# An attention loop of 32 pipelined steps: the order of two exponentials and the reciprocal, a constant row by matmul, scaling in pieces, and a second buffer for turned tiles

## The chip, the cores and the metric

The kernel runs on the 8 cores of one Trainium2 chip. Each core computes one of the 8 batch elements alone, with its own copy of the weights; the cores exchange nothing. The metric is the device time of the slowest core in microseconds (us).

## The reference, cut to what matters

For each batch element x is 2048 x 1024. The first half is a windowed attention with 16 heads of 64 columns, added to x; the second half is a feed-forward part whose result is turned into spike counts and added again.

```python
# attention, on xn = layernorm(x)
g = xn @ Wg.T + bg ; v = xn @ Wv.T + bv              # per head: 64 columns
corr = (mask * cosine(g_i, g_j) + 1) / 2             # mask: i-128 <= j <= i
fitness_i = 1 / (denom_i * sum_i(1/denom_i)),  denom_i = mean_j(corr) + 0.5
attn = softmax_j(corr * fitness_i, inside the mask)
x = x + (attn @ v) @ Wo.T + bo
# feed-forward, on layernorm(x)
h = relu(xn @ W_fc.T) ** 2 ; y = h @ W_proj.T
x = x + (number of spikes of a 5-step integrator driven by y) / 5
```

The softmax is computed as an exponential of the scores, multiplied by a band mask of ones and zeros, a sum by a matmul with ones, and a multiplication of the weighted values by the reciprocal of that sum. The reciprocal is exp(-ln(sum)), two activations on ScalarE. The constant part of each score drops out of the softmax. The bias of the values passes through the softmax unchanged, so that (bv @ Wo.T + bo) is one constant row that is added to every token.

## The kernel before, in words

The program is written out by hand, one instruction stream for each engine, with semaphores between them. PE, ACT, DVE, POOL and SP below are TensorE, ScalarE, VectorE, GpSimd and SyncE. It has three stages.

Stage 1, the projections. Loop over 16 tiles of 128 tokens: layernorm, turning by TensorE, the matmuls for g (L433) and v (L462), the normalised and the divided copy of g, turned (L413) into the large bf16 tensor `R1`. The last value tile, number 15, is computed in the last turn of this loop. Then come a reduction that gives `scale2`, and two things that stand between the stages: the constant row, 16 matmuls of `bvrep` with `wo_sb` (L482) that DVE adds to `bo` in `cvec` (L705), and the multiplication of the first copy of g by `scale2` in place, 8 DVE instructions of 128x2048 (L708). Scores wait for the piece that they read.

Stage 2, the attention loop, steps d = 0 to 39. Steps 0 to 31 each do two units u = 2d and 2d+1 (a unit is a pair of heads over 256 queries). Other work lags behind the units in the same steps: step d does the output projection of chunk d-5 (8 matmuls, L592, "O" below; a chunk is 128 tokens by 512 columns, so two chunks make a token tile), the residual of chunk d-6 on DVE (L732), and, for token tile tt, the statistics at step 7+2tt (L753, L756), 1/std (L806, L809) and the normalised copy `x2n` (L762) at step 8+2tt, the turning of `x2n` by PE into `psT1` and its copy by ACT into `xt2` (L892) at step 9+2tt. SP stores `x2` and `xt2` to memory and loads the residual input `xr` for tile tt+2 when both chunks of tile tt are done. There are two buffers of `xr` and of `x2`, and one of `xt2`. From step 32 on there are no units, and each step does two of the 128 blocks of the first feed-forward matmul (L550) instead.

Inside a step the order on each engine is fixed:

- PE: O(d), score(2d+2), turning (odd steps from 9), score(2d+3), the ones matmuls of step d into bank 5, the value matmuls of step d into bank 4. `psT1` is the same PSUM bank as the one that odd chunks of O use.
- ACT: exponential of unit 2d (L863), ln (L877, into `lnd`) and exp (L881, into `rec`) for step d-1, 1/std, exponential of unit 2d+1, copy to `xt2`.
- DVE: mask of unit 2d (L713), residual chunk, `pvT` of step d-1 (bank 4 times `rec`, L741), mask of unit 2d+1, statistics or `x2n`.
- POOL: adds `cvec` to each `xr` tile (L402) once it has landed; DVE's residual waits for that. POOL also issues the loads of the feed-forward weights, which cast f32 to bf16 on the way: 4 MB (bf16) at the end of stage 1, then 3 MB after the value matmuls of step 11 (L391), 3 MB after step 19 (L395, L382), 3 MB after step 27 (L382), and the last 3 MB after the last O.

Stage 3, the feed-forward matmuls (L550, L574) in four blocks of 512 tokens, with squares and spike counts on DVE.

Of the kernel before, what the change touches and what calls it, by code (L numbers as in the profile page):

```python
# [17 lines left out]
LV = 3  # L18
# [32 lines left out]
def build_core():  # L51
# [12 lines left out]
    onesb = nc.dram_tensor("onesb", [128, 64], BF16, kind="ExternalInput")  # L64
    band = nc.dram_tensor("band", [128, 1024], BF16, kind="ExternalInput")
# [37 lines left out]
    o = 4864  # L103
# [3 lines left out]
    frb = [at(f"frb{i}", o + 2 * KB * i, 512, F32) for i in range(3)]  # L107
# [43 lines left out]
    lnd = at("lnd", w, 512, F32)  # L151
    rec = at("rec", w + 2 * KB, 512, F32)
    x2n = at("x2n", w + 4 * KB, 1024, BF16)
    xt2 = at("xt2", w + 6 * KB, 1024, BF16)
# [37 lines left out]
    s_O, s_xb, s_x2 = sem("O"), sem("xb"), sem("x2")  # L192
# [3 lines left out]
    s_t2, s_xt2, s_xst = sem("t2"), sem("xt2"), sem("xst")  # L196
# [88 lines left out]
    def sync_program(sp):  # L285
# [17 lines left out]
        def load_xT2(b):  # L303
            sp.wait_ge(s_xst, 16 * 4 * (b + 1))
# [19 lines left out]
        for tt in range(NT):  # L324
# [5 lines left out]
            if tt >= 1:  # L330
                sp.wait_ge(s_xt2, tt)
                sp.dma_start(out=xtd[tt - 1, :, :], in_=xt2[:]).then_inc(s_xst, 16)
# [3 lines left out]
        sp.dma_start(out=xtd[NT - 1, :, :], in_=xt2[:]).then_inc(s_xst, 16)  # L336
# [20 lines left out]
    def gpsimd_program(gp):  # L357
# [28 lines left out]
        gp.wait_ge(s_cv, 2)  # L386
        for tt in range(NT):
            if tt == 4:
                gp.wait_ge(s_PV, 12)
                for k in range(4, 7):  # L390
                    gp.dma_start(out=wfcB[:, 4096 * (k - 4):4096 * (k - 3)],  # L391
                                 in_=wfcT[128 * k:128 * (k + 1), :]).then_inc(s_wfc, 16)
            if tt == 8:
                gp.wait_ge(s_PV, 20)
                gp.dma_start(out=wfcB[:, 4096 * 3:4096 * 4], in_=wfcT[128 * 7:128 * 8, :]  # L395
                             ).then_inc(s_wfc, 16)
                load_wproj(wpA, 0, 8, s_wp[0])
            if tt == 12:
                gp.wait_ge(s_PV, 28)
                load_wproj(wpB, 8, 20, s_wp[1])  # L400
            gp.wait_ge(s_xr[tt % 2], 16 * (tt // 2 + 1))
            gp.tensor_tensor(xr[tt % 2][:], xr[tt % 2][:], cvec[:], ALU.add).then_inc(s_xb, 1)  # L402
# [5 lines left out]
    def tensor_program(te):  # L408
# [13 lines left out]

        turn_x(0)
        for t in range(NT + LV):
# [29 lines left out]
            if t >= LV:  # L454
                v = t - LV
                if v > 0:
                    te.wait_ge(s_vev, v)
                for nh in range(2):
                    if v == 0:
                        te.wait_ge(s_wv[nh], 16)  # L460
                    for k in range(NC):
                        mm = te.matmul(bank(4 + nh), xnT[v % 5][:, 128 * k:128 * k + 128],  # L462
                                       wv_sb[:, 1024 * k + 512 * nh:1024 * k + 512 * nh + 512],
                                       start=(k == 0), stop=(k == NC - 1))
                mm.then_inc(s_V, 1)
# [9 lines left out]


        te.wait_ge(s_bvr, 1)
        te.wait_ge(s_wo, 16)
        te.wait_ge(s_g, 2 * NT)
        for nh in range(2):  # L480
            for c in range(NC):
                mm = te.matmul(bank(2 + nh), bvrep[:, 128 * c:128 * c + 128],  # L482
                               wo_sb[:, 1024 * c + 512 * nh:1024 * c + 512 * nh + 512],
                               start=(c == 0), stop=(c == NC - 1))
            mm.then_inc(s_cm, 1)

        def score(u):
            g, p = u // 8, u % 8
            qa, b0 = 2 * g, SB[u % 2]
            if u < 8:  # L490
                te.wait_ge(s_scl, p + 1)
            if u == 0:
                te.wait_ge(s_hT, len(HT))
            if u == 1:
                te.wait_ge(s_cv, 2)
# [84 lines left out]
        score(1)  # L580
# [369 lines left out]
```

## Time and profile before

| | us |
|---|---|
| median of 3 runs | 856.11 (855.87 to 857.42) |
| the profiled execution | 853.91 |
| its span, slowest core (core 2) | 852.9 |
| spans of the other cores | 832.1 to 850.7 |
| PE busy in the span | 744.8 (87%) |
| DVE busy | 497.6 (58%) |
| ACT busy | 283.9 (33%) |
| POOL busy | 83.2 (10%) |

The profile is of one execution and shows its slowest core. Times in its rows are microseconds from the start of the span, unless marked ns. A busy share is an average over stages with different limits. Stage 1 ends near 195 us, the attention loop lies between 199 and 427 us, and stage 3 runs from there to the end.

### The profile page before, as it was taken

The numbers are of one execution on the slowest core, as the hardware profiler recorded it, in microseconds if no ns is written. First come the engines' busy times: TensorE is split into PE (matmuls) and PEld (weight loads), VectorE is DVE, ScalarE is ACT, GpSimd is POOL, SyncE is SP. The second block draws the span as 40 slices with busy tenths as digits, with TensorE's granted clock in tenths as the row PEclk, the third lists the DMA queues.
The fourth block names the chain that finished last, engine by engine and source line by source line (L and its number), as shares of the span: only waits on it lengthen the run. The fifth ranks groups of instructions, "written<-read, shape, count | busy, mean of one in ns | idle before, by whom it ended". The sixth has DMA issues, their size and how long they took to land.

```text
span 852.9 us, 13091 instructions; the slowest of 8 cores (832.1 to 852.9 us)
## 1 busy us (share of the span) xinstructions
PE 744.8 (87%) x4512; PEld 360.2 (42%) x4512; DVE 497.6 (58%) x735; ACT 283.9 (33%) x449; POOL 83.2 (10%) x53
## 2 busy tenths in 40 slices
PE   0669999985777576878899999999999999999996
PEld 0235555542434243443444444444444444444442
DVE  1389999846477474874532566334663335643357
ACT  0155665643667463763331002320023300133000
POOL 2012212213021221213000000000000000000000
PEclk9799999997699788898999999999999999999999
DMA  9981121007638669496591121011120002200021
GB/s 182 187 166 50 50 67 59 2 1 138 110 112 165 182 172 224 125 193 179 109 224 51 50 79 70 0 51 50 62 87 1 1 13 87 76 24 1 12 88 50
DMA packets 29968, 75.68 MB, mean 89 GB/s; under 512 B 2768, under 2 KB 6992, under 8 KB 28880
## 3 DMA queue, kind: packets, MB, share of 16 engines
q1 hardware_dynamic: 19392, 51.77, 18.4%
q0 software_dynamic: 10512, 23.07, 17.8%
q8 instruction: 38, 0.62, 0.3%
q14 instruction: 26, 0.21, 0.1%
HBM read 76.93 MB, written 20.97 MB: 115 GB/s over the span
## 4 chain that ended last, share of the span: by engine, by line
PE 73%; DMA 9%; DVE 7%; ACT 5%; issue 5%; DVEq 0%; ACTq 0%; POOL 0%; SPq 0%; POOLq 0%
PE ps L550 26%; PE ps L574 24%; PE ps L462 6%; DMA xtd<-xt 5%; PE ps L433 5%; PE ps L592 3%; DMA wg_sb<-wgT 3%; PE psT L413 3%; ACT e L863 2%; DVE e L713 2%; PE ps L524 1%; DVE cnt L777 1%; ACT lnd L877 1%; PE ps L445 1%; PE ps L448 1%
## 5 line engine op out<-in xcount | busy, mean ns | idle before, releaser
L869 ACT ACTIVATE frb<-ps 128x512 f32<-128x512 f32 x128 | 76.2, 597 | 311.1 <-PE ps L550 297.2
L720 DVE TENSOR_TENSOR hA<-frb 128x512 bf16<-128x512 f32 x96 | 64.8, 693 | 80.8 <-ACT frb L869 80.8
L777 DVE SCALAR_TENSOR_TENSOR cnt<-ps,cnt 128x512 bf16<-128x512 f32 x128 | 88.6, 692 | 15.8 <-DVE cnt L772 5.4
L592 PE MATMUL ps<-wo_sb,pvT 128*128 128x512 bf16 x256 | 71.9, 432 | 19.7 <-ACT xt L892 19.7
L574 PE MATMUL ps<-wpB,hA 128*128 128x512 bf16 x384 | 85.7, 380 | 0.0
L772 DVE TENSOR_SCALAR cnt<-ps 128x512 bf16<-128x512 f32 x32 | 22.0, 688 | 94.2 <-PE ps L574 94.2
L713 DVE TENSOR_TENSOR e<-e,band_sb 128x1024 bf16<-128x1024 bf16 (+1 forms) x64 | 50.3, 788 | 39.0 <-ACT e L863 38.0
L433 PE MATMUL ps<-wg_sb,xnT 128*128 128x512 bf16 x256 | 62.8, 401 | 7.1 <-DMA wg_sb<-wgT 3.9
L550 PE MATMUL ps<-xT2a,wfcA 128*128 128x512 bf16 x256 | 66.4, 382 | 0.0
L550 PE MATMUL ps<-xT2b,wfcA 128*128 128x512 bf16 x256 | 65.7, 380 | 0.0
L550 PE MATMUL ps<-xT2a,wfcB 128*128 128x512 bf16 x256 | 65.7, 379 | 0.0
L550 PE MATMUL ps<-xT2b,wfcB 128*128 128x512 bf16 x256 | 65.7, 379 | 0.0
L863 ACT ACTIVATE e<-ps 128x1024 bf16<-128x1024 f32 (+1 forms) x64 | 61.8, 989 | 6.5 <-PE ps L506 6.5
L462 PE MATMUL ps<-wv_sb,xnT 128*128 128x512 bf16 x256 | 59.1, 385 | 1.2 <-ACT R L848 1.2
L574 PE MATMUL ps<-wpA,hA 128*128 128x512 bf16 x256 | 58.0, 379 | 0.0
L574 PEld LDWEIGHTS ps<-wpB,hA 128*128 128x128 bf16 x384 | 37.6, 98 | 45.3
L402 POOL TENSOR_TENSOR xr<-xr,cvec 128x1024 f32<-128x1024 f32 x16 | 39.9, 2494 | 141.0 <-DMA xr<-xin 141.0
L592 PEld LDWEIGHTS ps<-wo_sb,pvT 128*128 128x128 bf16 x256 | 25.1, 107 | 53.3 <-issue 32.8
L374 POOL TENSOR_TENSOR gh<-ghat,inv_sb 128x1024 bf16<-128x1024 bf16 x16 | 30.4, 1900 | 148.6 <-DVE inv_sb L671 148.6
L720 DVE TENSOR_TENSOR hB<-frb 128x512 bf16<-128x512 f32 x32 | 22.1, 692 | 33.1 <-ACT frb L869 33.1
L433 PEld LDWEIGHTS ps<-wg_sb,xnT 128*128 128x128 bf16 x256 | 25.3, 102 | 37.7 <-issue 13.8
L550 PEld LDWEIGHTS ps<-xT2a,wfcB 128*128 128x128 bf16 x256 | 25.1, 98 | 30.4 <-issue 0.3
(93 smaller groups left out, 1021.4 us busy)
## 6 DMA issues: line engine op xcount, KB each, us to landing
xa<-xin SPq DMA_DIRECT2D x16, 512.0 KB, 4.0
xr<-xin SPq DMA_DIRECT2D x16, 512.0 KB, 6.0
x2d<-x SPq DMA_DIRECT2D x16, 512.0 KB, 3.4
x2r<-x2d SPq DMA_DIRECT2D x16, 512.0 KB, 3.6
out<-ob SPq DMA_DIRECT2D x32, 256.0 KB, 2.0
wfcA<-wfcT POOLq DMA_DIRECT2D x4, 1024.0 KB, 22.8
xtd<-xt SPq DMA_DIRECT2D x16, 256.0 KB, 5.4
wfcB<-wfcT POOLq DMA_DIRECT2D x4, 1024.0 KB, 16.4
```

Source lines behind the costliest of these rows:

```text
L374: gp.tensor_tensor(heads(gh2[t % 2][:]), heads(ghat[t % 3][:]), by_head(inv_sb, H * t, 256), ALU.mult).then_inc(s_g2, 1)
L402: gp.tensor_tensor(xr[tt % 2][:], xr[tt % 2][:], cvec[:], ALU.add).then_inc(s_xb, 1)
L433: mm = te.matmul(bank(2 + nh), xnT[t % 5][:, 128 * k:128 * k + 128], wg_sb[:, 1024 * k + 512 * nh:1024 * k + 512 * nh + 512], start=(k == ...
L462: mm = te.matmul(bank(4 + nh), xnT[v % 5][:, 128 * k:128 * k + 128], wv_sb[:, 1024 * k + 512 * nh:1024 * k + 512 * nh + 512], start=(k == ...
L550: mm = te.matmul(bank(FB[F % 4]), wfc(k, f), rhs, start=(k == 0), stop=(k == NC - 1))
L574: mm = te.matmul(bank(y0 + nh), hid(f)[:, 128 * tti:128 * tti + 128], wproj(f, nh), start=(f == 0), stop=(f == NF - 1))
L592: mm = te.matmul(bank(nh), pvT[g % 2][:, 256 * c + 128 * (tt % 2):256 * c + 128 * (tt % 2) + 128], wo_sb[:, 1024 * c + 512 * nh:1024 * c + ...
L713: ve.tensor_tensor(e, e, shares(band_sb, u), ALU.mult).then_inc(s_m, 1)
L720: ve.tensor_tensor(hid(f), frb[F % 3][:], frb[F % 3][:], ALU.mult).then_inc(s_h, 1)
L777: op = ve.scalar_tensor_tensor(cnt[(n + k) % 2][:], y, TH[k], cnt[(n + k - 1) % 2][:], ALU.is_gt, ALU.add)
L863: sc.activation(shares(e_sb[u % 4], u), scores(u), AF.Exp).then_inc(s_e, 1)
L869: sc.activation(frb[F % 3][:], bank(FB[F % 4]), AF.Relu).then_inc(s_r, 1)
```

## The change

It does six things, all between the end of stage 1 and the end of the attention loop.

1. ACT does both exponentials of the step's units first, then ln and exp, then 1/std and the copy to `xt2`. DVE does both masks first, then the residual chunk, `pvT`, and the rest. `lnd` is gone: ln writes `rec` and exp works in place.
2. The scaling by `scale2` is cut from 8 instructions of 128x2048 to 32 of 128x512 (`scaled`). Four stand before the loop, the others in pairs after the masks of step d, for units 2d+4 and 2d+5, in those steps where these begin a new block: steps 0 and 1, 6 to 9, 14 to 17 and 22 to 25.
3. POOL no longer adds `cvec` to `xr`. Instead each O begins with one more matmul, of the constant `w64` (128x128, each value 1/64) with `cvh` (128x512 of bf16: the constant row in the upper 64 partitions, its rounding error in the lower 64).
4. The 16 matmuls of the constant row move from the end of stage 1 into steps 1 and 2, 8 each; DVE's additions move to steps 2 and 3, and the making of `cvh` (a copy of 128x1024 and a subtraction of 64x1024) to step 4. O(0) at step 5 waits for it.
5. The last value tile moves from the end of stage 1 to behind score(1); its copy by ACT follows the exponential of unit 1.
6. `xt2` gets two buffers, with a semaphore for each.

```diff
@@ PE, the loop @@
         score(0)
         score(1)
+        values(NT - 1)
         for d in range(NB):
+            if 1 <= d <= 2:
+                constant_row(d - 1)
             ...
+                te.matmul(bank(nh), w64_sb[:], cvh[:, 512 * nh:512 * nh + 512], start=True,
+                          stop=False)
                 for c in range(NC):
                     mm = te.matmul(bank(nh), ...
-                                   start=(c == 0), stop=(c == NC - 1))
+                                   start=False, stop=(c == NC - 1))
@@ ACT, the loop @@
             if d < ND:
                 exps(2 * d)
+                exps(2 * d + 1)
+            if d == 0:
+                out_v(NT - 1)
             if 0 < d <= ND:
                 q = d - 1
                 sc.wait_ge(s_den, q + 1)
-                sc.activation(lnd[:], bank(5), AF.Ln).then_inc(s_ln, 1)
-                sc.wait_ge(s_ln, q + 1)
                 if q > 0:
                     sc.wait_ge(s_pv, q)
-                sc.activation(rec[:], lnd[:], AF.Exp, scale=-1.0).then_inc(s_rec, 1)
+                sc.activation(rec[:], bank(5), AF.Ln).then_inc(s_ln, 1)
+                sc.wait_ge(s_ln, q + 1)
+                sc.activation(rec[:], rec[:], AF.Exp, scale=-1.0).then_inc(s_rec, 1)
             tt = at_step(d, 8)
             if tt is not None:
                 rstd_of(tt, s_mv2, s_lv2, s_rs2)
-            if d < ND:
-                exps(2 * d + 1)
             tt = at_step(d, 9)
             if tt is not None:
                 sc.wait_ge(s_t2, tt + 1)
-                if tt > 0:
-                    sc.wait_ge(s_xst, 16 * tt)
-                sc.activation(xt2[:], psT[1][:], AF.Identity).then_inc(s_xt2, 1)
+                if tt >= 2:
+                    sc.wait_ge(s_xst[tt % 2], 16 * (tt // 2))
+                sc.activation(xt2[tt % 2][:], psT[1][:], AF.Identity).then_inc(s_xt2, 1)
@@ DVE @@
+        def scaled(u):
+            g, p = u // 8, u % 8
+            if g % 2 == 0 and u < 2 * ND:
+                a = BLK * (g // 2) + 512 * p
+                ve.tensor_scalar(R1[:, a:a + 512], R1[:, a:a + 512], scale2[:, p:p + 1], None,
+                                 ALU.mult).then_inc(s_scl, 1)
             ...
-                ve.wait_ge(s_xb, tt + 1)
+                ve.wait_ge(s_xr[tt % 2], 16 * (tt // 2 + 1))
             ...
+            if d == 4:
+                ve.wait_ge(s_cv, 2)
+                ve.tensor_copy(cvh[:], cvec[:]).then_inc(s_ch, 1)
+                ve.wait_ge(s_ch, 1)
+                ve.tensor_tensor(cvh[64:128, :], cvec[64:128, :], cvh[64:128, :], ALU.subtract
+                                 ).then_inc(s_ch, 1)
@@ POOL @@
-            gp.wait_ge(s_xr[tt % 2], 16 * (tt // 2 + 1))
-            gp.tensor_tensor(xr[tt % 2][:], xr[tt % 2][:], cvec[:], ALU.add).then_inc(s_xb, 1)
```

Three places show how the order moves. The first is PE at the border of stage 1 and the loop. In these rows `gh` is the divided copy of g, `R` is `R1` (score matmuls), `bvrep` marks the constant row, and `onesb_sb` the sums. Before:

```order
L413 MATMUL psT<-ident_sb,gh_96 128x128 x8
L462 MATMUL ps<-wv_sb,xnT_83 128x512 x16
L482 MATMUL ps<-wo_sb,bvrep 128x512 x16
L503 MATMUL ps<-R_74 128x256 x2
L506 MATMUL ps<-R_74 128x128 x2
```

and in the changed kernel:

```order
L412 MATMUL psT<-ident_sb,gh_98 128x128 x8
L505 MATMUL ps<-R_76 128x256 x2
L508 MATMUL ps<-R_76 128x128 x2
L505 MATMUL ps<-R_76 128x256 x2
L508 MATMUL ps<-R_76 128x128 x2
L429 MATMUL ps<-wv_sb,xnT_85 128x512 x16
```

The scores of the first two units stand ahead of the last value tile, and the constant row has gone from here; it comes as two groups of 8 in steps 1 and 2.

The second place is ACT over two consecutive steps in the middle of the loop, an even one and an odd one. Before:

```order
L863 ACTIVATE e_97<-ps 128x1024
L877 ACTIVATE lnd<-ps 128x512
L881 ACTIVATE rec<-lnd 128x512
L806 ACTIVATE lnv<-mv 128x1
L809 ACTIVATE rstd<-lnv 128x1
L863 ACTIVATE e_98<-ps 128x1024
L863 ACTIVATE e_99<-ps 128x1024
L877 ACTIVATE lnd<-ps 128x512
L881 ACTIVATE rec<-lnd 128x512
L863 ACTIVATE e_100<-ps 128x1024
L892 ACTIVATE xt_115<-psT 128x1024
```

and in the changed kernel:

```order
L893 ACTIVATE e_99<-ps 128x1024
L893 ACTIVATE e_100<-ps 128x1024
L916 ACTIVATE rec<-ps 128x512
L918 ACTIVATE rec<-rec 128x512
L838 ACTIVATE lnv<-mv 128x1
L841 ACTIVATE rstd<-lnv 128x1
L893 ACTIVATE e_101<-ps 128x1024
L893 ACTIVATE e_102<-ps 128x1024
L916 ACTIVATE rec<-ps 128x512
L918 ACTIVATE rec<-rec 128x512
L927 ACTIVATE xt_116<-psT 128x1024
```

The second exponential of each step has moved ahead of ln and exp.

The third place is DVE over an even step and the odd one behind it, before:

```order
L713 TENSOR_TENSOR e_97<-e_97,band_sb 128x1024
L732 TENSOR_TENSOR x_109<-ps,xr_106 128x512
L741 TENSOR_TENSOR pvT_103<-ps,rec 128x512
L713 TENSOR_TENSOR e_98<-e_98,band_sb 128x1024
L762 TENSOR_SCALAR x2n<-x_108,mv,rstd 128x1024
L713 TENSOR_TENSOR e_99<-e_99,band_sb 128x1024
L732 TENSOR_TENSOR x_109<-ps,xr_106 128x512
```

and in the changed kernel, in one of the steps with pieces of the scaling:

```order
L726 TENSOR_TENSOR e_99<-e_99,band_sb 128x1024
L726 TENSOR_TENSOR e_100<-e_100,band_sb 128x1024
L717 TENSOR_SCALAR R_76<-R_76,scale_49 128x512 x2
L748 TENSOR_TENSOR x_110<-ps,xr_107 128x512
L759 TENSOR_TENSOR pvT_105<-ps,rec 128x512
L793 TENSOR_SCALAR x2n<-x_111,mv,rstd 128x1024
```

The residual chunk (L732, now L748) stood behind one mask and now stands behind two, and in twelve of the loop's steps behind two scaling pieces as well.

## Rows read from the trace of the kernel before

**Rows 1.** Waits: engine and line, waited for: us in total, times, longest.

```profile
ACT xt L892 <- DMA xtd<-xt: 27.5, 4, 10.4
```

**Rows 2.** Chain that ended last, in order: start us, us, what.

```profile
226.69 2.24 PE ps L592 x8
```

**Rows 3.** Timeline, border of stage 1 and loop: start us, us, engine, line, what, [idle before].

```profile
195.11 3.62 PE L482 MATMUL ps<-wo_sb,bvrep 128*128 128x512 bf16 x16
...
199.38 2.31 ACT L863 ACTIVATE e<-ps 128x768 bf16<-128x768 f32 x3 [2.98 <-PE ps L506]
199.44 8.22 DVE L708 TENSOR_SCALAR R<-R,scale 128x2048 bf16<-128x2048 bf16 x6
...
208.75 0.43 PE L524 MATMUL ps<-e,onesb_sb 128*64 128x256 bf16 x2 [7.31 <-DVE e L713]
```

**Rows 4.** Timeline, ACT, one pair of steps near 352 us.

```profile
352.63 0.60 ACT L877 ACTIVATE lnd<-ps 128x512 f32<-128x512 f32 x1
353.38 0.63 ACT L881 ACTIVATE rec<-lnd 128x512 f32<-128x512 f32 x1
353.92 0.19 ACT L806 ACTIVATE lnv<-mv 128x1 f32<-128x1 f32 x1
...
354.34 1.94 ACT L863 ACTIVATE e<-ps 128x1024 bf16<-128x1024 f32 x2
357.14 0.60 ACT L877 ACTIVATE lnd<-ps 128x512 f32<-128x512 f32 x1 [0.86 <-PE ps L533]
...
361.02 1.02 ACT L892 ACTIVATE xt<-psT 128x1024 bf16<-128x1024 bf16 x1 [1.60 <-PE psT L413]
...
362.85 0.61 ACT L877 ACTIVATE lnd<-ps 128x512 f32<-128x512 f32 x1
```

**Rows 5.** Timeline, PE and DVE, the same pair of steps.

```profile
358.84 0.68 DVE L713 TENSOR_TENSOR e<-e,band_sb 128x1024 bf16<-128x1024 bf16 x1
...
359.44 0.68 DVE L732 TENSOR_TENSOR x<-ps,xr 128x512 f32<-128x512 f32 x1
...
360.26 0.61 PE L413 MATMUL psT<-ident_sb,x2n 128*128 128x128 bf16 x8 [0.62 <-DVE x L732]
```

**Rows 6.** Timeline, POOL, SP and ACT, around the three weight loads.

```profile
261.38 1.64 POOL L391 DMA_DIRECT2D wfcB<-wfcT  x3 [8.28 <-PE ps L533]
268.36 0.66 SPq L300 DMA_DIRECT2D xr<-xin  x1
288.41 2.34 POOL L402 TENSOR_TENSOR xr<-xr,cvec 128x1024 f32<-128x1024 f32 x1 [23.01 <-DMA xr<-xin]
289.13 1.02 ACT L892 ACTIVATE xt<-psT 128x1024 bf16<-128x1024 bf16 x1 [10.37 <-DMA xtd<-xt]
312.32 0.58 POOL L395 DMA_DIRECT2D wfcB<-wfcT  x1 [8.14 <-PE ps L533]
338.51 2.34 POOL L402 TENSOR_TENSOR xr<-xr,cvec 128x1024 f32<-128x1024 f32 x1 [22.35 <-DMA xr<-xin]
...
363.20 1.06 POOL L382 DMA_DIRECT2D wpB<-wprojT  x1 [4.83 <-PE ps L533]
383.49 2.34 POOL L402 TENSOR_TENSOR xr<-xr,cvec 128x1024 f32<-128x1024 f32 x1 [14.18 <-DMA xr<-xin]
```

**Rows 7.** Timeline, one addition on POOL and the mask on DVE beside it.

```profile
241.01 2.35 POOL L402 TENSOR_TENSOR xr<-xr,cvec 128x1024 f32<-128x1024 f32 x1 [35.22 <-DMA xr<-xin]
...
241.28 2.62 DVE L713 TENSOR_TENSOR e<-e,band_sb 128x1024 bf16<-128x1024 bf16 x1 [0.52 <-ACT e L863]
```

**Rows 8.** Busy time by stretch, then granted clock, DMA share, GB/s.

```profile
203.60:227.50 23.90, 12.88 (x131) 8.24 (x132) 12.95 (x19) 12.56 (x19) 2.19 (x1) 0.50 0.97 161
226.70:386.70 160.00, 115.39 (x1273) 63.66 (x1274) 108.15 (x158) 96.82 (x143) 33.62 (x18) 0.88 0.67 162
352.60:373.20 20.60, 15.80 (x194) 9.00 (x195) 18.61 (x25) 14.78 (x24) 6.65 (x3) 1.00 0.65 146
261.40:288.40 27.00, 14.88 (x191) 8.56 (x188) 15.75 (x24) 12.98 (x21) 4.00 (x4) 0.95 0.95 185
```

More of the change, by code:

```diff
@@ L106, in build_core @@
     cvec = at("cvec", o + 6 * KB, 1024, F32)
-    frb = [at(f"frb{i}", o + 2 * KB * i, 512, F32) for i in range(3)]
+    cvh = at("cvh", o, 1024, BF16)
+    frb = [at(f"frb{i}", o + 2 * KB * (i + 1), 512, F32) for i in range(3)]
     o += 10 * KB
@@ L150, in build_core @@
     w += 8 * KB
-    lnd = at("lnd", w, 512, F32)
     rec = at("rec", w + 2 * KB, 512, F32)
     x2n = at("x2n", w + 4 * KB, 1024, BF16)
-    xt2 = at("xt2", w + 6 * KB, 1024, BF16)
+    xt2 = [at(f"xt2{i}", w + 6 * KB * i, 1024, BF16) for i in range(2)]
     ob = [at(f"ob{i}", w + 2 * KB * i, 512, F32) for i in range(3)]
@@ L303, in load_xT2 @@
         def load_xT2(b):
-            sp.wait_ge(s_xst, 16 * 4 * (b + 1))
+            for i in range(2):
+                sp.wait_ge(s_xst[i], 16 * 2 * (b + 1))
             if b >= 2:
@@ L335, in sync_program @@
         sp.wait_ge(s_xt2, NT)
-        sp.dma_start(out=xtd[NT - 1, :, :], in_=xt2[:]).then_inc(s_xst, 16)
+        sp.dma_start(out=xtd[NT - 1, :, :], in_=xt2[(NT - 1) % 2][:]
+                     ).then_inc(s_xst[(NT - 1) % 2], 16)
         load_xT2(1)
@@ L421, in turn_x, with values @@
             turn(psT[0], xn[t % 2]).then_inc(s_trx, 1)
+        def values(v):
+            if v > 0:
+                te.wait_ge(s_vev, v)
+            for nh in range(2):
+                if v == 0:
+                    te.wait_ge(s_wv[nh], 16)
+                for k in range(NC):
+                    mm = te.matmul(bank(4 + nh), xnT[v % 5][:, 128 * k:128 * k + 128],
+                                   wv_sb[:, 1024 * k + 512 * nh:1024 * k + 512 * nh + 512],
+                                   start=(k == 0), stop=(k == NC - 1))
+            mm.then_inc(s_V, 1)
         turn_x(0)
-        for t in range(NT + LV):
+        for t in range(NT + LV - 1):
             if t < NT:
@@ L453, in tensor_program @@
                 turn(psT[1], ghat[q % 3]).then_inc(s_trh, 1)
[L454 to L465, printed above, removed]
+            if LV <= t < NT + LV - 1:
+                values(t - LV)
             if 2 <= t <= NT + 1:
@@ L792, in vector_program @@
             if b == 0:
-                ve.wait_ge(s_xst, 16 * NT)
+                for i in range(2):
+                    ve.wait_ge(s_xst[i], 16 * NT // 2)
                 ve.wait_ge(s_t2, NT)
@@ L825, in scalar_program, with out_v @@
         out_x(0)
-        for t in range(NT + LV):
+        def out_v(v):
+            sc.wait_ge(s_V, v + 1)
+            sc.activation(vtile(v), bank(4, 2), AF.Identity).then_inc(s_vev, 1)
+        for t in range(NT + LV - 1):
             if t + 1 < NT:
@@ L925, in prep_inputs @@
         "onesb": np.ones((128, 64), dtype=bf),
+        "w64": np.full((128, 128), 1 / 64, dtype=bf),
         "band": np.tile(band, (1, 4)).astype(bf),
```

96 lines of the change are left out of this document (50 added, 46 removed).

## Prediction

> **What bounds the kernel now.** I read the chain that ended last, in order of time, first. Stage 3 is TensorE without a gap and the change leaves its instructions alone. Between the stages and in the attention loop the chain hops from engine to engine, so the loop is bound by hand-offs and waits. The first output projection begins at 226.69 [rows 2]. Then the timeline.
>
> At the border, TensorE does 16 matmuls of the constant row (3.62), and DVE scales `R1` from 199.44 for 8.22; TensorE stood idle for 7.31 before the first ones matmul at 208.75 [rows 3]. The granted clock in the 24 us behind this hole was 0.50, that is 1.2 GHz; over steps 5 to 31 (226.70 to 386.70, 160.0 us) it was 0.88, and 1.00 in an undisturbed stretch of two pairs of steps [rows 8].
>
> In that stretch a pair of steps takes 362.85 - 352.63 = 10.2 us. ACT waits twice in it: 0.86 for the ones matmuls (exponential, mask, ones, ln, one after the other) and 1.60 for the turning [rows 4]. TensorE is busy for 15.80 / 2 = 7.9 of it [rows 8].
>
> The third thing is the wait for the one `xt2` buffer: 27.5 us in all, the longest 10.4 [rows 1]. These waits stand behind the weight loads. The load issued at 261.38 was still crowding the queues when `xr`, issued at 268.36, landed by 288.41, and ACT's wait ended at 289.13 [rows 6].
>
> 13.5 pairs of 10.2 and about 24 us of the large `xt2` waits make 162, close to the 160.0 measured; the clock thus costs little in this sum.
>
> **The change, part by part.** Sums are against the profiled execution's own 853.9; the median of the runs is 2.2 above it.
>
> *Start of the loop.* The scores of unit 0 need one scaling piece and not eight. The old last value tile ended where the constant row begins, at 195.11, so it began 3.6 before, near 191.5; the scores also wait for the copy of the last turned tile, which takes some 1.0, and start near 192.9 in its place. Two scores (0.7) and the last value tile (16 matmuls of 128x512 take 3.62 [rows 3]) reach 197.2, its copy (1.02 for the same shape, L892 in [rows 4]) 198.4. The first ones matmul can start there, 10.3 before 208.75. From there to the first projection the old loop took 226.69 - 208.75 = 17.9 for five steps. In the new order ACT's own work sets such a light step: two exponentials at 2.31 / 3 = 0.77 [rows 3] and ln plus exp, 0.75 + 0.54 (start to start, [rows 4]), 2.8 in all, so five take 14.2. To this come the constant row, 3.6 on TensorE at 2.4 GHz and twice that at 1.2 GHz, partly beside ACT: I take 3.6; and `cvh` in step 4, for which O(0) waits: two DVE instructions of about the length of a residual and a half, some 2.3, of which `pvT` to O hides 0.6, so 1.7. That makes 19.5: the first projection near 217.9, 8.8 earlier. If the clock falls in the light steps it is still low in the first steps with projections: 0.8 off. **Gain 8.0**, bounds 3 (constant row at 1.2 GHz and three slow steps) and 13 (everything beside ACT). The scaling pieces that move into the loop: the trace has no 128x512 piece. Below, a quarter of the 8.22 / 6 = 1.37 of a piece beside POOL, 0.34; above, a residual's 0.68 [rows 5]. I take 0.35, since the old pieces were themselves slowed by POOL's additions; a pair of pieces is 0.7.
>
> *The pair of steps.* Let T be the moment in an odd step when ACT goes on from the second exponential to ln. DVE's second mask starts 0.2 later and holds DVE for 0.6 (358.84 to 359.44 [rows 5]). The residual chunk, now behind it, is done at T + 1.5. Only then may the turning start, since it overwrites that bank: T + 1.6, and its 0.61 and a hand-off of 0.15 bring the copy to `xt2` to T + 2.4. ACT would have been ready at T + 1.3, so this is a new wait of 1.1 behind which both next exponentials and the next odd projection stand. The copy and the two exponentials (0.92 each, 1.83 for two between 361.02 and 362.85 [rows 4]) end at T + 5.15. The even step is ACT back to back: 0.75 + 0.54 + 0.42 (1/std, 353.92 to 354.34) + 1.83 = 3.5. Pair: 8.7. Six odd steps have scaling pieces ahead of the residual: 6 x 0.7 over 13.5 pairs adds 0.3. TensorE in the pair: 7.9 plus two `w64` matmuls. 16 matmuls of 128x512 took 3.62 [rows 3], so 0.23 each: 8.4, plus about half a microsecond in which the value matmuls wait for `pvT`: 8.9. Both engines are near the same length; I take 9.1, bounds 8.4 (TensorE alone) and 10.2. **Gain 13.5 x 1.1 = 15.** POOL's additions, which stretched a mask from 0.68 to 2.62 [rows 5, 7], are gone; that is part of these 1.1, as 10.2 contains one such stretch.
>
> *The stall behind each weight load.* A store of `xt2` was needed again two steps after its issue, and came up to 10.4 late [rows 1]; with two buffers it is needed four steps, some 18 us, after its issue, two steps or 9 us more, so it is in time or late by a us. What is late next is `xr`. It is issued when tile tt is done and needed at the residual of tile tt+2, three steps on: with steps of 5.15, 3.5 and 5.15 that is 13.0 after the issue. Count from the issue B of the weight load (end of step 11, 19, 27): the next `xr` goes out near B + 6.5 (before: B + 7.0) and is needed at B + 19.5. It landed at B + 27.0, B + 26.2 and B + 20.3 before (288.41 - 261.38, 338.51 - 312.32, 383.49 - 363.20 [rows 6]). The stalls become 7.5, 6.7 and 0.8, 15 in place of 24. **Gain 9**, bounds -17 and 24. Behind the waiting residual stand `pvT`, hence the value matmuls and all of TensorE.
>
> *The clock.* TensorE is now needed for over 90% of a pair. Each us at 1.2 GHz loses about 0.45 us, where before it mostly lay in waits. After each of two stalls I expect 7 to 10 us of low clock: 18 x 0.45, **loss 8**, bounds 0 and 20.
>
> *The rest.* `w64` in the five projections behind step 31, where TensorE has no gap: 5 x 0.22, **loss 1**. Moving the value tile's end later by 2 us delays the first 4 MB of weights and the first `xr` by as much; both are needed more than 20 us later. `lnd` merged into `rec` makes ln wait for `pvT` of the step before, which is done by then.
>
> Sum: 853.9 - 8 - 15 - 9 + 8 + 1 = 830.9.
>
> **The rivals.** (a) *The loads take it back.* Steps are shorter, so `x2`'s store and `xr`, issued in the same step as the weight load is, may be only 2 us ahead of it (before: about 4). If that `xr` is caught too, it is needed at B + 10.9 and lands with the load's end: stalls of 16.1, 15.3 and 9.4, 41 in place of 15. 857 if at all three, 840 at one. For it: DMA share 0.95 in the burst [rows 8]. Against: 0.5 MB needs far less than 11 us outside a burst. 15 in 100, mostly for one or two.
>
> (b) *Fair sharing.* If the queues shared the engines evenly, store and `xr` (1 MB) at half of the 185 GB/s would land in 11 us, inside the 13: no stalls, no clock loss, 831 - 15 - 8 = 808. Against it, 20 us for the `xr` issued at 268.36 [rows 6]. For it, the shorter loop changes where loads fall, and that `xr` had a store ahead of it. 12 in 100.
> The Trainium skill (DMA: Bandwidth & Descriptors, section on queues, rings and completion order) says that each DMA engine serves its queues in turn, packet by packet; by it the load would get its turn and this rival's time would hold. The trace's 20 us speak against taking it as equal shares.
>
> (c) *Slower: the clock stays down.* With sparse light steps and stalls TensorE could be held at 1.2 GHz through most of the loop. A pair then needs 2 x 8.4 = 16.8 of it and not 9.1. It decides when the low share passes (23 + 8) / 0.45 = 69 us of the loop's 140; at 92 us the time is 864. Before, 0.88 over 160 us means 38 us. A fuller TensorE speaks against it: 6 in 100.
>
> (d) *Much as before*: the new wait for the turning eats the pair's gain, and loads the rest: 2 in 100.
>
> **The numbers.** The forecast has 65 in 100, with its own range of 822 to 840. The median of plain runs may lie 2 above the profiled one, and the slowest core here was slower than the others by 2 or more, which may not repeat; I leave 831. The range for 8 in 10 takes in one caught load above (847) and most of (b) below (810). A difference under 0.2% could not be told from none. Faster: 65 + 12 + 13 of (a) + 1 of (d) = 91. Same: 1 each of (a) and (d), 2. Slower: 6 of (c) and 1 of (a), 7.
>
> **What the changed kernel's profile would show.** First ones matmul near 198 to 200 and first projection near 218. An undisturbed pair (ln to ln over two steps) of 9.1, with ACT waiting 1.1 for the turning and no 0.86 for the ones. No wait of `xt2` for a DMA; in its place DVE's residual waits for `xr`, about 7 us twice, ended by a landing about 26 us after the weight load's issue. No DVE mask over 0.7. Step 32 near 386.4 - 24 = 362. Granted clock over the loop about 0.9. The prediction is wrong if pairs stay near 10, or if `xr` waits reach 16 or vanish.

## The result and the profile after

The changed kernel takes 820.97 us in the median against 855.99 us for the kernel before: a ratio of 0.9586, 95% interval 0.956 to 0.9611. Some executions of the kernels here are slower, with whole dies at a lower clock; the ratios are taken from the means of the others, 820.35 and 855.79 here. The profiled execution has a span of 818.0 us on its slowest core, against 852.9, so 34.9 us are to be found.

The border of stage 1 and the loop, PE and the last DVE instruction for `cvh`, in the timeline of the changed kernel (start us, us, engine, line, what, [idle before]):

```profile
191.80 5.31 PE L429 MATMUL ps<-wv_sb,xnT 128*128 128x512 bf16 x16
...
198.38 0.30 PE L526 MATMUL ps<-e,onesb_sb 128*64 128x256 bf16 x2 [0.83 <-ACT R L860]
...
199.16 1.90 PE L483 MATMUL ps<-wo_sb,bvrep 128*128 128x512 bf16 x8
...
211.97 1.22 DVE L774 TENSOR_TENSOR cvh<-cvec,cvh 64x1024 bf16<-64x1024 f32 x1
...
213.34 0.58 PE L598 MATMUL ps<-cvh,w_sb 128*128 128x512 bf16 x1 [1.29 <-DVE cvh L774]
213.71 3.62 PE L601 MATMUL ps<-wo_sb,pvT 128*128 128x512 bf16 x8
```

The first ones matmul stands at 198.38 where it was at 208.75 [rows 3], and the first chunk of the projection at 213.34 where it was at 226.69 [rows 2]. The clock was up when the constant row was made (8 matmuls in 1.90) and down when the first projection ran (8 in 3.62). It was also down in the first part of the last value tile, whose 16 matmuls took 5.31, where the 16 of the constant row took 3.62 before [rows 3]; the granted clock of that stretch was 0.68 (us, PE, PEld, DVE, ACT, POOL, then granted clock, DMA share, GB/s):

```profile
191.80:197.10 5.30, 5.30 (x21) 1.97 (x20) 1.64 (x4) 1.50 (x2) 0.00 (x0) 0.68 0.00 0
```

A plain pair of steps on ACT, which answers to [rows 4]:

```profile
290.04 1.02 ACT L927 ACTIVATE xt<-psT 128x1024 bf16<-128x1024 bf16 x1 [1.25 <-PE psT L412]
290.96 1.94 ACT L893 ACTIVATE e<-ps 128x1024 bf16<-128x1024 f32 x2
292.76 0.62 ACT L916 ACTIVATE rec<-ps 128x512 f32<-128x512 f32 x1
...
294.43 1.94 ACT L893 ACTIVATE e<-ps 128x1024 bf16<-128x1024 f32 x2
296.25 0.60 ACT L916 ACTIVATE rec<-ps 128x512 f32<-128x512 f32 x1
...
298.82 1.02 ACT L927 ACTIVATE xt<-psT 128x1024 bf16<-128x1024 bf16 x1 [1.24 <-PE psT L412]
```

From copy to copy 8.78 us. ACT's only wait is the 1.25 for the turning. A pair with scaling pieces takes about 9.35 (ln to ln over two steps).

The first of the two large stalls, in rows of POOL, SP and DVE, which answers to [rows 6], and the same on DVE at the second load:

```profile
245.64 1.60 POOL L394 DMA_DIRECT2D wfcB<-wfcT  x3 [45.73 <-PE ps L535]
...
252.06 0.63 SPq L303 DMA_DIRECT2D xr<-xin  x1
...
273.41 0.69 DVE L748 TENSOR_TENSOR x<-ps,xr 128x512 f32<-128x512 f32 x1 [7.27 <-DMA xr<-xin]
...
318.60 0.69 DVE L748 TENSOR_TENSOR x<-ps,xr 128x512 f32<-128x512 f32 x1 [6.28 <-DMA xr<-xin]
```

`xr` was issued 6.4 after the weight load and landed about 27.8 after it. The waits list says what is left of this kind (us in total, times, longest), and has no wait of `xt2` for a DMA any more [rows 1]:

```profile
ACT xt L927 <- PE psT L412: 30.7, 15, 5.1
PE ps L526 <- DVE pvT L759: 23.5, 15, 8.3
DVE x L748 <- DMA xr<-xin: 15.7, 3, 7.3
ACT rec L916 <- DVE pvT L759: 12.0, 2, 6.5
```

The long entries of lines 1, 2 and 4 are the same stalls seen from other engines. Last, busy time by stretch (us, PE, PEld, DVE, ACT, POOL, granted clock, DMA share, GB/s) over the first step with a projection, the stretch behind each of the two large stalls, three plain pairs, and the loop from step 5 to 32:

```profile
212.40:219.20 6.80, 5.87 (x35) 2.68 (x37) 2.73 (x5) 2.12 (x4) 0.00 (x0) 0.50 0.99 157
270.40:280.70 10.30, 5.86 (x31) 2.64 (x32) 6.34 (x12) 1.23 (x2) 0.00 (x0) 0.50 0.72 235
314.80:325.00 10.20, 4.96 (x23) 2.05 (x23) 6.29 (x12) 1.23 (x2) 0.00 (x0) 0.50 1.04 252
281.20:308.20 27.00, 24.65 (x300) 14.07 (x294) 21.84 (x38) 21.86 (x34) 1.42 (x2) 1.00 0.68 156
212.10:353.20 141.10, 116.04 (x1299) 64.97 (x1299) 102.37 (x182) 94.86 (x143) 4.04 (x6) 0.90 0.83 192
```

TensorE is busy for 91% of the plain pairs (24.65 of 27.00) against 77% before (15.80 of 20.60 [rows 8]). Where the 34.9 us are, with three points as marks, the ln of step 5 (before at 225.93, now 212.12), the ln of step 32 (386.42, now 353.22) and the end of the last turning (427.55, now 392.71): 13.8 up to step 5, 19.4 in steps 5 to 31, 1.6 behind them.

### The profile page after: what moved, and what is told of

Its sections match the earlier page's. It is cut to its first block, busy times and chain, and to the rows that moved or that the text cites. A ratio compares the mean times of both kernels' runs of the same rounds, so it can differ in the third digit from the quotient of the medians.

```text
span 818.0 us, 13181 instructions; the slowest of 8 cores (804.1 to 818.0 us)
## 1 busy us (share of the span) xinstructions
PE 738.5 (90%) x4544; PEld 358.0 (44%) x4544; DVE 483.9 (59%) x761; ACT 282.4 (35%) x449; POOL 43.0 (5%) x37
## 4 chain that ended last, share of the span: by engine, by line
PE 77%; DMA 9%; DVE 6%; issue 4%; ACT 3%; DVEq 0%; POOL 0%; SPq 0%; ACTq 0%; POOLq 0%
PE ps L552 27%; PE ps L576 25%; PE ps L429 7%; PE ps L444 6%; DMA xr<-xin 5%; DMA wg_sb<-wgT 3%; PE ps L601 3%; PE psT L412 3%; ACT e L893 2%; DVE cnt L808 1%; PE ps L526 1%; DVE x L748 1%; DVE pvT L759 1%; PE ps L456 1%; PE ps L459 1%
## 5 line engine op out<-in xcount | busy, mean ns | idle before, releaser
L601 PE MATMUL ps<-wo_sb,pvT 128*128 128x512 bf16 x256 | 65.6, 403 | 0.0
L726 DVE TENSOR_TENSOR e<-e,band_sb 128x1024 bf16<-128x1024 bf16 (+1 forms) x64 | 42.2, 671 | 30.5 <-ACT e L893 30.0
L444 PEld LDWEIGHTS ps<-wg_sb,xnT 128*128 128x128 bf16 x256 | 25.2, 102 | 36.2 <-issue 12.2
L552 PEld LDWEIGHTS ps<-xT2b,wfcB 128*128 128x128 bf16 x256 | 25.1, 98 | 30.2
L552 PEld LDWEIGHTS ps<-xT2b,wfcA 128*128 128x128 bf16 x256 | 25.0, 98 | 30.2
```

The costliest lines, as they stand in the source:

```text
L444: mm = te.matmul(bank(2 + nh), xnT[t % 5][:, 128 * k:128 * k + 128], wg_sb[:, 1024 * k + 512 * nh:1024 * k + 512 * nh + 512], start=(k == ...
L552: mm = te.matmul(bank(FB[F % 4]), wfc(k, f), rhs, start=(k == 0), stop=(k == NC - 1))
L601: mm = te.matmul(bank(nh), pvT[g % 2][:, 256 * c + 128 * (tt % 2):256 * c + 128 * (tt % 2) + 128], wo_sb[:, 1024 * c + 512 * nh:1024 * c + ...
L726: ve.tensor_tensor(e, e, shares(band_sb, u), ALU.mult).then_inc(s_m, 1)
```

## Experiments

Theory at the outset: the gain has three sources that lie in different places, the start, the order inside the step, and the waits behind weight loads; the last is only partly gone, since `xr` takes over from the store of `xt2`. Rivals: one edit (the buffer, or POOL's additions) is the whole gain; or the pieces of the scaling made the early start. Ratios are to the kernel before, and the changed kernel's is 0.9586; a time in this section that is given for a ratio is that ratio times 856, so the changed kernel is 821. Where an interval below overlaps the changed kernel's, no difference between the two is shown by it.

### One buffer for the turned tiles

```diff
-                if tt >= 2:
-                    sc.wait_ge(s_xst[tt % 2], 16 * (tt // 2))
-                sc.activation(xt2[tt % 2][:], psT[1][:], AF.Identity)
+                if tt >= 1:
+                    sc.wait_ge(s_xst[(tt - 1) % 2], 16 * ((tt - 1) // 2 + 1))
+                sc.activation(xt2[0][:], psT[1][:], AF.Identity)
```

> The changed kernel with one buffer for the turned tiles, as before the change. Theory (the second buffer only moves the stall on to the load of xr): the store of xt2 issued behind a weight load is needed two steps after its issue, so the copy waits some 10 us per load where the residual now waits 7; the two stalls overlap. 3 us more for each of two loads and up to 6 at the third, where xr is nearly in time: 821 + 6 to 12, near 829. Rival (the buffer is what brought the gain, with nothing behind it): the old 24 us of waits come back on top of the 15.7 that the residual waits, 840 to 845.

Measured: 0.9782 (0.9746 to 0.9818), 837. Between the two and nearer the rival. The plain pair stayed at 8.8. Its waits list:

```profile
ACT xt L927 <- DMA xtd<-xt: 40.5, 4, 16.3
...
DVE x L748 <- DMA xr<-xin: 2.7, 1, 2.7
```

The overlap is as the theory has it: the wait for `xr` all but vanishes, 15.7 to 2.7. But the wait that takes its place is 40.5 and not some 10 for each load. The store went out at 256.19, 8 us behind the weight load of 248.01; it was wanted two steps later, at 262.6, and ACT went on at 278.87, 30.9 behind the load. In the changed kernel the second buffer is worth 17 us.

### The second buffer alone, on the kernel before

```diff
-    xt2 = at("xt2", w + 6 * KB, 1024, BF16)
+    xt2 = [at(f"xt2{i}", w + 6 * KB * i, 1024, BF16) for i in range(2)]
-                sc.activation(lnd[:], bank(5), AF.Ln).then_inc(s_ln, 1)
+                sc.activation(rec[:], bank(5), AF.Ln).then_inc(s_ln, 1)
```

> The kernel before with the second buffer for turned tiles alone (ln writes rec and exp works in place, since the buffer takes the place of lnd). Theory (what is late next is xr): of the 24 us of waits for xt2's store, the residual takes over most, since xr's landing and POOL's addition end within 2 us of the store's landing. The loop gets one step further before it stops, 3 to 5 us per load: 856 - 10 = 846, range 842 to 851. Rival (the waits just go): 856 - 24 = 832.

Measured: 0.9935 (0.9892 to 0.9977), 850. The rival is out by 18 us, and the theory's 846 by 4. The stalls moved on, to a later one than expected, because POOL's addition stands between the landing and DVE:

```profile
267.88 0.62 SPq L300 DMA_DIRECT2D xr<-xin  x1
...
288.17 2.34 POOL L405 TENSOR_TENSOR xr<-xr,cvec 128x1024 f32<-128x1024 f32 x1 [22.53 <-DMA xr<-xin]
...
290.68 0.69 DVE L735 TENSOR_TENSOR x<-ps,xr 128x512 f32<-128x512 f32 x1 [10.16 <-POOL xr L405]
```

Before, ACT went on at 289.13 [rows 6]; here DVE goes on at 290.68. The same edit gives 5.6 us here (2 to 9 by the interval) and 17 in the changed kernel.

### The old order inside the step, the rest changed

```diff
             if d < ND:
                 exps(2 * d)
-                exps(2 * d + 1)
...
                 rstd_of(tt, s_mv2, s_lv2, s_rs2)
+            if 0 < d < ND:
+                exps(2 * d + 1)
```

and on DVE the second mask goes back behind `pvT`.

> The changed kernel with the old order inside a step: one exponential, ln and exp, then the other exponential on ACT; one mask, residual, pvT, then the other mask on DVE. All else as changed. Theory (the order is worth about 1 us of each pair of steps): a pair goes from 8.8 to about 9.7, since the chain exponential, mask, ones, ln comes back, 13.5 pairs: 821 + 12 = 833, range 828 to 838. Rival (the shorter pair comes from taking POOL's additions away, which stretched DVE's masks): the pair stays under 9.1 and the time under 825.

Measured: 0.9648 (0.9619 to 0.9676), 826. The plain pair rose to 9.7 in its first half of the loop and 10.2 in the second, as expected; ACT's wait for the ones matmuls is back:

```profile
336.57 0.60 ACT L917 ACTIVATE rec<-ps 128x512 f32<-128x512 f32 x1 [0.92 <-PE ps L535]
```

The total moved by 5 and not by 12. Part of the longer pairs is taken out of the stalls: with slower steps `xr` is wanted later, and DVE's wait for it is 10.4 in place of 15.7. The order counts in the light steps too: from the ln of step 1 to that of step 5 this run took 15.6, where the changed kernel takes 12.6. The order is worth 1 us and more in a pair, 3 us in the light steps and some 5 us in the whole.

### The new order alone, on the kernel before

```diff
                 exps(2 * d)
+                exps(2 * d + 1)
...
                 masked(2 * d)
+                masked(2 * d + 1)
```

(with the second exponential and mask taken from their old places, and ln waiting for `pvT` of the step before).

> The kernel before with the new order inside a step alone (both exponentials, then ln and exp; both masks, then the residual). One xt2 buffer, POOL's additions and the start as before. Theory (order is worth 5 to 8 us in itself, but the store of xt2 then holds longer, as in the run with one buffer, since steps are shorter and the load's end stays where it is): the pair falls from 10.2 to about 9.5, of that half is given back in the waits: 856 - 5 = 851, range 848 to 856. Rival (the edits simply add up): 856 - 10 = 846 or less.

Measured: 0.9893 (0.9861 to 0.9925), 847. The total agrees with the rival, the place with neither. The pair did not get shorter: 10.5 us. Most of the gain is in the light steps ahead of step 5 (from the ln of step 1 to that of step 5 11.3 us, 2.8 each, against 16.2, 4.1 each); from there to the ln of step 32 it is 2.3. The wait for the turning grew to 2.98 where the changed kernel has 1.24, in rows of POOL, DVE, PE and ACT:

```profile
350.17 2.47 POOL L402 TENSOR_TENSOR xr<-xr,cvec 128x1024 f32<-128x1024 f32 x1 [8.05 <-DMA xr<-xin]
350.34 3.45 DVE L713 TENSOR_TENSOR e<-e,band_sb 128x1024 bf16<-128x1024 bf16 x2
...
354.54 0.61 PE L413 MATMUL psT<-ident_sb,x2n 128*128 128x128 bf16 x8 [1.90 <-DVE x L733]
...
355.29 1.02 ACT L890 ACTIVATE xt<-psT 128x1024 bf16<-128x1024 bf16 x1 [2.98 <-PE psT L413]
```

The two masks took 3.45 beside an addition, and the turning waited for the residual behind them. With POOL's additions in place DVE's masks average 911 ns here; without them, in the changed kernel, 671 ns. The new order puts two masks ahead of the residual, and a stretched one is then on the path of the turning. The waits for the store of `xt2` are 33.4 us here.

### POOL's additions back, no `w64`

```diff
-                te.matmul(bank(nh), w64_sb[:], cvh[:, 512 * nh:512 * nh + 512], start=True,
-                          stop=False)
...
+            gp.wait_ge(s_xr[tt % 2], 16 * (tt // 2 + 1))
+            gp.tensor_tensor(xr[tt % 2][:], xr[tt % 2][:], cvec[:], ALU.add).then_inc(s_xb, 1)
```

> The changed kernel with POOL adding the constant row to xr again and neither the w64 matmul nor cvh. Theory (POOL's additions cost DVE and delay xr): each stall behind a weight load grows by 2.4, masks or the scaling are stretched by up to 2 us once per pair, of which a third is on the path; the w64 matmuls give back 0.2 per chunk, 6 in all: 821 + 5 + 8 - 6 = 828, range 823 to 834. Rival (the addition lay in POOL's idle time at no cost, and w64 only adds matmuls): 815.

Measured: 0.9695 (0.966 to 0.973), 830, as the theory. Five of the six plain pairs take 9.7 to 11.2, three of them 10.0 to 10.5, though TensorE has less to do. The sixth, from the ln at 303.64, took 8.63: its addition, at 304.66, ran beside no mask, and the residual beside it, with one input in PSUM, kept its 0.68. Two masks beside one addition, DVE and POOL:

```profile
291.96 2.80 POOL L408 TENSOR_TENSOR xr<-xr,cvec 128x1024 f32<-128x1024 f32 x1 [9.22 <-DMA xr<-xin]
...
292.47 3.44 DVE L731 TENSOR_TENSOR e<-e,band_sb 128x1024 bf16<-128x1024 bf16 x2
...
295.84 0.68 DVE L753 TENSOR_TENSOR x<-ps,xr 128x512 f32<-128x512 f32 x1
```

The two take 3.44 in place of 1.28, and the residual comes behind them. Over this run, the two above and both kernels, order and additions stand with and without each other: the pair is 10.2 with the old order and the additions (the kernel before), mostly 10.0 to 10.5 with the new order and the additions, 9.7 to 10.2 with neither, and 8.8 with the new order and no additions. The Trainium skill (SBUF — State Buffer, "Who interferes with whom") says that a DVE instruction with two inputs in SBUF contends with a GpSimd instruction that reads SBUF, and that such contention is an exclusive lock. The masks have both inputs in SBUF. From the first mask's start to the end of the addition, which had begun before it, are 2.3 us, and the masks lose 2.2: the trace agrees.

### The scaling in large instructions

```diff
-        for u in range(4):
-            scaled(u)
+        for p in range(NC):
+            ap = R1[:].rearrange("p (b k) -> p b k", b=4)[:, :, 512 * p:512 * p + 512]
+            ve.tensor_scalar(ap, ap, scale2[:, p:p + 1], None, ALU.mult).then_inc(s_scl, 1)
```

> The changed kernel with the scaling in 8 instructions of 128x2048 ahead of the first mask, none in the loop. Theory (the last value tile, moved behind the first scores, ends at 197 and hides the scaling, 8 x 0.7 = 5.6 from 190.6 to 196.2): the start is no later by more than 1 us, and the six odd steps that hold scaling pieces lose 0.6 each, so 821 - 3 = 818. Rival (the pieces made the early start): the masks of units 0 and 1 come 4.5 us later and all behind them, 825 or more.

Measured: 0.9541 (0.9513 to 0.9569), 817, as the theory, though the interval overlaps that of the changed kernel.

```profile
192.05 5.39 DVE L722 TENSOR_SCALAR R<-R,scale 128x2048 bf16<-128x2048 bf16 x8 [0.18 <-DVE scale L706]
197.36 1.02 DVE L727 TENSOR_TENSOR e<-e,band_sb 128x768 bf16<-128x768 bf16 x2
...
200.44 0.30 PE L526 MATMUL ps<-e,onesb_sb 128*64 128x256 bf16 x2 [0.83 <-ACT R L859]
```

Both masks are done before the value tile's copy ends, and the first ones matmul waits for that copy (ACT R), as in the changed kernel. Stage 1 ran 1.5 later in this execution, so the start is 0.6 later in its own terms. The pairs that hold pieces in the changed kernel fall from 9.4 to 8.8. So the early start does not come from cutting up the scaling, and the moved value tile and constant row are what is left; no run moves these two back. The pieces bring nothing and cost some 4 us by the middle of the two ratios, whose intervals overlap.

### The residual between the masks

```diff
                 masked(2 * d)
-                masked(2 * d + 1)
-                scaled(2 * d + 4)
-                scaled(2 * d + 5)
             oc = x2_chunk(d)
...
+            if d < ND:
+                masked(2 * d + 1)
```

(and the pieces behind `pvT`).

> The changed kernel with DVE's residual between the two masks, and the scaling pieces behind pvT; ACT's order stays as changed. Theory (in odd steps the turning, and with it the copy to xt2 and both next exponentials, waits for the residual behind the second mask): ACT's wait of 1.2 to 1.8 falls by 0.6 in a plain odd step and by 1.2 in one with pieces, 13 of them: 821 - 9 = 812, range 809 to 816, unless TensorE's own 8.4 of a pair holds it at 8.4 or more (then 815). Rival (the new order needs both masks first, as the ones matmuls wait for them): no gain, 820 to 823.

Measured: 0.9559 (0.9498 to 0.962), no difference to the changed kernel that can be told. The plain pair is 8.8 as before, the wait for the turning still 1.24. The theory falls: the residual is not what the turning waits for. The timeline of PE in that kernel shows what it is:

```profile
294.81 0.30 PE L526 MATMUL ps<-e,R 128*64 128x256 bf16 x2 [0.25 <-DVE pvT L758]
...
295.37 0.39 PE L598 MATMUL ps<-cvh,w_sb 128*128 128x512 bf16 x1
295.60 1.89 PE L601 MATMUL ps<-wo_sb,pvT 128*128 128x512 bf16 x7
...
297.75 0.62 PE L412 MATMUL psT<-ident_sb,x2n 128*128 128x128 bf16 x8
```

The turning stands behind the projection and a score on PE, and these stand behind the value matmuls of the even step, which wait for `pvT`. The residual was done at 296.58, the turning began at 297.75 because PE was not there sooner. The chain of a pair is: two exponentials, ln, exp, `pvT`, value matmuls, `w64`, projection, score, turning, copy, and again.

### Without `w64`, alone and with the residual between the masks

```diff
-                te.matmul(bank(nh), w64_sb[:], cvh[:, 512 * nh:512 * nh + 512], start=True,
-                          stop=False)
```

> The changed kernel without the w64 matmul, so the constant row is left out of the sum; all else stays. Theory (a plain pair is held at 8.8 by two chains of nearly equal length: one over TensorE, v, w64, O, score, turning, and one over masks, residual, turning): the first gets shorter by 0.2 in the odd step, the second not, so a pair stays at 8.7 and the time falls only where TensorE has no gap, behind step 31 and at low clock: 821 - 3 = 818. Rival (TensorE's work alone is the bound): 32 x 0.23 = 7 less, 814.

> The kernel without w64 and with the residual between the masks: both chains get shorter. Theory of two equal chains: a plain pair falls to 8.3 to 8.5, where each edit alone leaves it at 8.7 to 8.8; time 814 to 816. Rival (another wait holds the pair at 8.8): 8.7 or more in the pair.

Both kernels leave the constant row out of the result and serve for the timing only.

Measured: 0.9551 (0.9516 to 0.9587) alone, 0.9499 (0.9472 to 0.9525) with both. A plain pair is 8.63 and 8.57. The chain over PE gave 0.15 of the 0.22 that a `w64` matmul takes, and then the chain over the residual held it, as the theory of two chains has it; with both edits the pair fell by 0.06 more and not to 8.5 or below. The trace of the run with both says what holds it at 8.57, in rows of PE and DVE:

```profile
292.35 1.90 PE L599 MATMUL ps<-wo_sb,pvT 128*128 128x512 bf16 x8
292.88 0.68 DVE L743 TENSOR_TENSOR x<-ps,xr 128x512 f32<-128x512 f32 x1
...
294.51 0.62 PE L412 MATMUL psT<-ident_sb,x2n 128*128 128x128 bf16 x8
```

The residual is done at 293.56, 0.95 before the turning, which follows the projection and a score on PE without a wait. It is the chain over PE again, and 8.57 is its 8.79 less the 0.22 of one `w64`: only the one in the odd step lies in that chain. The theory took both chains to get shorter and did not say by how much; the 8.3 to 8.5 would need more than this one matmul. The total with both is 7 us under the changed kernel, near the 814 to 816 expected. About 2 of it lie in the first pair, which runs at the low clock (12.0 to 10.3), and 3 in the four pairs with and behind the stalls; the plain pairs give 0.2 each.

### The weight loads spread

```diff
-        gp.wait_ge(s_PV, 12)
         for k in range(4, 7):
+            gp.wait_ge(s_PV, 12 + 2 * (k - 4))
```

(and the loads of `wpA` and `wpB` in parts of 1 MB, two steps apart).

> The changed kernel with the weight loads of the loop issued as single MB, two steps apart (after the value matmuls of steps 11, 13, 15, 19, 21, 23, 27, 29, 31), in place of 3 MB at once. Theory (the residual waits for xr because a burst of 3 MB holds the queues for 26 us): a burst of 1 MB holds them for 8 or 9 us, xr has 13, so the 15.7 us of waits and the low clock behind them (6) go: 821 - 20 = 801, range 798 to 808. Rival (the queues are short of bandwidth over the loop as a whole): the waits are spread and not less, 816 to 824.

Measured: 0.9492 (0.9446 to 0.9539), 813. Two fifths of the expected gain, and between the ranges of theory and rival. DVE's wait at the first load fell from 7.27 to 2.41; at the second it stayed:

```profile
267.85 0.69 DVE L758 TENSOR_TENSOR x<-ps,xr 128x512 f32<-128x512 f32 x1 [2.41 <-DMA xr<-xin]
...
313.91 0.69 DVE L758 TENSOR_TENSOR x<-ps,xr 128x512 f32<-128x512 f32 x1 [7.28 <-DMA xr<-xin]
```

In step 19 SP also issues the load of the first turned block, 1 MB, ahead of the next `xr` in the same queue. With the residual between the masks on top:

> The changed kernel with both the spread weight loads and the residual between the masks. Theory: the two gains lie in different places (stalls behind loads; the plain pair), so they add up: 801 - 8 = 793, range 789 to 800. Rival (with shorter pairs the transfers become the bound, since they are busy for over 80% of the loop): no better than the spread loads alone, 801 or more.

Measured: 0.9492 (0.945 to 0.9533), the same as the spread loads alone. The rival's number, but not for its reason: the second edit is worth nothing by itself either.

### The best version

Spread loads, large scaling, and the load of the turned block out of the crowded step:

```diff
-            if tt == 6:
+            if tt == 8:
                 load_xT2(0)
```

> The spread weight loads, with the second MB of wpA after step 25 and the load of the first turned block (1 MB on SP) moved from step 19 to step 23, and the scaling in 8 large instructions ahead of the loop. Theory (the 6.5 us stall left in the run with spread loads comes from 1 MB of weights and 1 MB of turned tiles issued in the same step 19; the pieces cost 3): ratio to before 0.949 - 0.008 (stall and the low clock behind it) - 0.004 = 0.937, about 803. Rival (bandwidth over the stretch as a whole, not bunching): the stall comes back elsewhere, 0.944 or more.

Measured: 0.9391 (0.935 to 0.9431), 804, within 1 us of the expectation and faster than both kernels. The waits for `xr` and the loop in its trace (the columns as in the windows above):

```profile
DVE x L757 <- DMA xr<-xin: 5.5, 2, 2.8
```

```profile
212.00:350.00 138.00, 125.16 (x1397) 70.06 (x1398) 106.94 (x175) 102.71 (x157) 5.86 (x9) 0.99 0.95 217
```

The granted clock over this stretch, the loop and 14 us behind it, is 0.99 and TensorE is busy for 91% of it. From step 9 on all pairs but two are at 8.8. The transfer engines are now busy for 95% of this stretch: the bandwidth was there, the bunching was the fault. The waits for `xr` had been 10.9 us with the spread loads alone; which of the two further moves of a load took the rest away, no run tells apart.

## Why the prediction was right, point by point

The prediction was 831 with a range of 810 to 847; 821 was measured, 1 us outside the forecast's own 822 to 840. The direction and the main mechanisms held. Its sum was a gain of 23 and 35 was measured. The start was too small by 5.8, steps 5 to 31 by 3.4 and the rest by 2.6.

- **Start of the loop**, 8.0 forecast, 13.8 measured up to the ln of step 5. The first ones matmul was put at 198.4 and stands at 198.38, which is luck in part: the scores began at 191.3 and not at 192.9, and the value tile, partly at low clock, took 5.31 and not 3.62. The first projection was put at 217.9 and stands at 213.3. Two steps failed here by about the same amount. One is "I take 3.6": the constant row was charged in full, but PE had room for it beside ACT. The four steps from the ln of step 1 (199.51) to that of step 5 (212.12) took 12.6, 3.15 each, where ACT's own work is 2.8; in the run of the new order alone, without the row in the loop, they took 11.3, so the row cost about 1.3. The other is "so five take 14.2": between the first ones matmul and the first projection lie four steps, not five, and of the 2.35 that were left beside these four 1.3 was the wait for `cvh` (forecast 1.7). The low clock behind the light steps lay over the first step with a projection only, 3.6 for its 8 matmuls. The first pair took 12.0, where the run with large scaling took 9.2 at a clock of 1.00; these 3 us or so stand in steps 5 to 31 (forecast 0.8).
- **The pair**, 9.1 forecast, 8.8 plain and 9.35 with pieces measured: over 7.5 pairs of the one kind and 6 of the other the mean is 9.0, as laid out (8.7 and 0.3 for the pieces), without the margin added by hand. The wait for the turning was forecast at 1.1 and is 1.24. Its cause was named wrongly in part: the residual behind two masks is one of two chains of about one length, and moving it away changed nothing, since it allows a pair of 8.63 (the run without `w64`) and the other chain, over `pvT`, the value matmuls and the projection, 8.79. That one was in the text as TensorE's 8.9 per pair. A scaling piece was put at 0.35 and takes 0.346. POOL's additions were called a part of the 1.1 us; the runs show that the new order shortens no pair in which an addition runs beside the masks.
- **The stalls**, 7.5, 6.7 and 0.8 forecast, 15.7 in all measured: 7.27, 6.28 and 2.19, all behind `xr`, which landed 27.8 after the first load's issue (forecast 27.0). This step is right in size and place. The third lies behind the ln of step 32, and the two steps with the large ones took 10.1 and 9.1 in place of 3.5, so steps 5 to 31 lost 12.2 by them and not 15.
- **The clock**, a loss of 8 forecast. From 270.4 to 280.7 and from 314.8 to 325.0 it was at 0.50, 1.2 GHz; PE had stood idle for 8.3 up to 274.84 and for 7.2 up to 320.04. The odd step behind each stall took 9.2 (274.79 to 283.98) and 8.8 in place of some 5.8: 6.3 in both. This and the stalls make up most of the 3.4.
- **The rest**, a loss of 1 forecast, a gain of 1.6 measured. The last of the old waits, 5.5 for `xt2` before step 32, was followed by low clock in the kernel before: the next projection took 3.57 there, where the one after it took 1.73. This went with the wait and was not in the sum.
- **The rivals.** Loads that take it back did not occur: the `xr` issued just ahead of each load was in time. Even sharing is refuted by 21.2 us from issue to landing for the `xr` of 252.06. The clock did not stay down: 0.90 over the loop, 1.00 in the plain pairs. What the two queues did from 256 to 266, in the middle of the first burst, says more of the sharing (POOL's queue, then SP's: packets, MB, share of the 16 engines):

```profile
q0 software_dynamic: 196, 1.38, 85.9%
q1 hardware_dynamic: 182, 0.68, 18.6%
```

The packets are nearly equal in number, and POOL's took over four times the engines' time and carried twice the bytes. By the Trainium skill's rule (DMA: Bandwidth & Descriptors, queues, rings and completion order) each engine serves its queues in turn by packets. The trace agrees in this stretch, and it shows that equal turns are not equal shares; rival (b) took the one for the other.

## What to carry to other kernels

Before taking a wait away, work out which transfer or engine is late next and when it will be wanted: the same second buffer gave 5.6 us in the kernel before, where the next transfer and an addition behind it were as late, and 17 in the changed one. Edits that hide each other's cost have to be tried together: a new order of the step gave nothing per pair while another engine stretched DVE's instructions, and 1 us and more once it did not. Where two chains are of nearly the same length, shortening one gives only the difference: here 0.15 of 0.22. And a stall behind a large background load can be a matter of bunching, not of bandwidth: the same bytes in parts of 1 MB, two steps or more apart, and one other large load moved out of the same step, took away two thirds of the waits and nearly all of the low clock.

## What the runs showed of the hardware

- A mask of 0.68 us on DVE took 2.62 beside an addition on POOL of 2.35 [rows 7], and two masks took 3.44 beside one of 2.80. Averages over all 64 masks of a run were 671 to 673 ns without and 788 to 911 ns with the additions.
- While a cast load of 3 MB from POOL's queue was under way, 0.5 MB on SP's queue needed 21.2 us from issue to landing, where the median of that load over the whole run is 7.1. It had a store of 0.5 MB ahead of it in its queue.
- From 256 to 266 us, under the same burst, the two queues moved 196 and 182 packets, and these took 85.9% and 18.6% of the transfer engines' time.
- The transfer engines ran at a share of 0.95 and 217 GB/s over 138 us while TensorE was busy for 91% of the same time at a granted clock of 0.99.
